# TensorE's loop is cut at another place, and one matmul group is moved behind another, in a state-space mixer kernel

## The chip, the cores and the metric

The kernel runs on one core of one Trainium2 chip. Its time is the device time in microseconds (us) of one launch. The kernel before takes 4619.97 us, the median of three runs (4616.38 to 4631.64). The core has five engines: TensorE (PE for its matmuls, PEld for its weight loads), VectorE (DVE), ScalarE (ACT), GpSimd (POOL) and SyncE (SP, which issues the DMAs). Each engine runs its own stream of instructions; they meet at semaphores only.

## The reference

Input `u` is 4 sequences of 4096 tokens with 512 features, float32. Per token:

```
xn   = layernorm(u)
z, x, B, C, dt, A, trap, angles = split(xn @ W_in.T)        # 32 heads of 32, state size 64
B, C = rotate(rms(B)+B_bias, angles), rotate(rms(C)+C_bias, angles)   # one bias a head
h_t  = a_t * h_(t-1) + x_t (outer) g_t*dt_t*B_t             # per head, a 32 x 64 state
y_t  = h_t . C_t + D * x_t
out  = u + (y * silu(z)) @ W_out.T + mlp(xn)                # mlp: a 64-wide middle with 16 units each
```

The recurrence runs over all 4096 tokens of each sequence.

## The kernel before, in words

**Tiling.** The recurrence is computed in chunks of 128 tokens: `n_iter` = 32 chunks, each with the 4 sequences side by side (512 columns). Inside a chunk the 32 heads are taken in 8 groups of 4 (`NG` = 8). The state of all heads stays in on-chip memory from chunk to chunk.

**Stages of a chunk.** A chunk has two stages on every engine. `main(it)` works through the 8 groups; on TensorE each group g has these steps, in the order of lines 1198 to 1239:

- `products(2g+1)` (L1117): C times B for the first two sequences, in 64 small matmuls of 64 rows by 32 columns;
- `rotate(g+1, 0, 0)` (L1180): the rotated bias of the next group's B, two matmuls into PSUM, which VectorE adds to the shared part (`head`, L819);
- `project(gp0, ...)` (L1087): the next group's x, 12 matmuls of 512 columns;
- `to_heads(g-1)` (L1162), not in group 0: 16 matmuls with a 64-column tile that turn features into the state's update of the group before. It waits for `fs_ok` (ScalarE, L609) and, ahead of it, `gate_ok` (VectorE). VectorE's `update_state` (L869) waits for it;
- `rotate(g+1, 0, 1)`: the same as the first rotate for C. It waits for `head_ok` of the first;
- `outputs(2g+1)` (L1136, L1145): 16 and 16 matmuls;
- `products(2g+2)`, `turn_x` (L1152), `rotate(g+1, 1, 0)`, the projection of z, `rotate(g+1, 1, 1)`, `outputs(2g+2)`, and the features (L1237, 8 matmuls).

In the last group, transposes of the next chunk's normalised input (`turn_u`, L1192) stand in place of the projections and rotations. In VectorE's stream of a group stand, in order: `scores` (L846), `head`, in groups 1 and 2 statistics of the next chunk's input (L781, which waits for the DMA `xn<-in_u_dram`), in groups 5 and 6 its normalisation, `head`, `update_state`, `combine` (L860, L863).

`tail(it)` then does two things interleaved: it projects the next chunk's time steps, B, C, angles and middle layer and its first x and z, and it multiplies this chunk's y with `W_out` (L1250, L1251, L1258) and stores it. Its first step is `project(cA, C_DTA)` (L1281), its last `project(gp1, DI)` (L1336).

**The loop.** `loop` (L278 to L286) writes on each engine: `tail(0)`, then a hardware loop over chunks 1 to 31 whose body is `main(it)`, `tail(it)`, then `main(32)`, `tail(32)` written out. The loop's closing instruction is a COMPARE_BRANCH (L282) that jumps back to the head, where a BRANCH_PREFETCH_HINT stands. On TensorE the jump so stands between the projection of z at the end of the tail and `products(1)` of the next chunk. All engines use this loop; ScalarE has its own form of it with `tables` ahead of `main` (L730 to L738). Semaphore counts, not the loops, order the engines against each other.

Of the kernel before, what the change touches and what calls it, by code (L numbers as in the profile page):

```python
# [36 lines left out]
NG = NH // HG  # L37
# [74 lines left out]
def mixer(nc, u, w_in, w_out, w_ffn, pcols, bout, mh_bias, consts, out, n_iter):  # L112
    with ExitStack() as ctx:
# [96 lines left out]
        def head_bank(g, q, which):  # L210

            return dA if g == 0 and which else dB

        def feat_bank(g):

            return gp1 if g == NG - 1 else gp0
# [10 lines left out]
        def const(name, rows=slice(0, P)):  # L227
            a, n = CC[name]
            return cst[rows, a:a + n] if a < N_KEEP else bshare[rows, a - N_KEEP:a - N_KEEP + n]
# [48 lines left out]
        def loop(eng, main, tail):  # L278

            tail(0, False, True)  # L280
            if n_iter > 1:
                with nc.Fori(1, n_iter, engines=bass.OrderedEngineSet([eng.engine]), hint_back_edge=True) as it:  # L282
                    main(it, True)
                    tail(it, True, True)
            main(n_iter, False)
            tail(n_iter, True, False)  # L286
# [793 lines left out]
        def _(pe):  # L1080
            mm = nc.tensor.matmul

            def project(bank, c0):

                for k in range(KD):
                    for i, (w, x) in enumerate(((w_hi, x_hi), (w_hi, x_lo), (w_lo, x_hi))):
                        m = mm(bank[:, :], w[:, k, c0:c0 + P], x[:, k, :], start=(k == 0 and i == 0),  # L1087
                               stop=(k == KD - 1 and i == 2))
                return m
# [11 lines left out]
            def products(it, n):  # L1101

                g, i = (n - 1) // 2, (n - 1) % 2
                pe.wait_ge(s_mul.sem, s_mul.at(it, n - 1))
                if n == 1:
                    pe.wait_ge(gw_ok.sem, gw_ok.at(it, 1))
                if i == 0:
                    pe.wait_ge(head_ok.sem, head_ok.at(it, 4 * g + 4))
                    pe.wait_ge(ft_ok.sem, ft_ok.at(it, 1))
                pe.sem_inc(pe_step, 1)  # L1110
                for b in range(2):
                    for q in range(2):
                        for j in range(2):
                            r = rows_of(j, b)
                            tok = (2 * i + b) * T
                            for part in range(0, T, T // 4):
                                m = mm(cbank[j ^ b][part:part + T // 4, (2 * q + j) * T:(2 * q + j + 1) * T],  # L1117
                                       bh[r, g % 2, q, tok + part:tok + part + T // 4], ch[r, g % 2, q, tok:tok + T],
                                       start=True, stop=True, skip_group_check=True)
                m.then_inc(cb_mm.sem, 1)  # L1120
# [28 lines left out]
            def turn_x(it, g):  # L1149
                pe.wait_ge(xt_ok.sem, xt_ok.at(it, g + 1))  # L1150
                for b in range(NB):
                    m = nc.tensor.transpose(gp0[:, b * P:(b + 1) * P], x_t[:, g % 2, b * T:(b + 1) * T], const("ident"))  # L1152
                m.then_inc(tr_mm.sem, 1)

            def to_heads(it, g):

                pe.wait_ge(fs_ok.sem, fs_ok.at(it, g + 1))
                into = gp1[:, 0:256].rearrange("p (q b d) -> p q b d", q=2, b=NB)
                for e in range(2):
                    for h in range(HG):  # L1160
                        q, j = h // 2, h % 2
                        m = mm(into[rows_of(j, e), q, e::2, :], mh[:, g * HG + h, :], fs[:, e::2, HD * h:HD * h + HD],  # L1162
                               start=True, stop=True, skip_group_check=True)
                m.then_inc(h_mm.sem, 1)

            def rotate(it, g, q, which):

                k = 4 * g + 2 * q + which
                if g:
                    pe.wait_ge(head_ok.sem, head_ok.at(it, k))  # L1170
                elif q:
                    pe.wait_ge(head_ok.sem, head_ok.at(it, k - 1))
                elif which:
                    pe.wait_ge(s_ok.sem, s_ok.at(it, 2))
                else:
                    pe.wait_ge(ms_ln.sem, ms_ln.at(it, 1))
                into = head_bank(g, q, which)[:, :].rearrange("p (c e t) -> p c e t", c=2, e=2)
                angles = trig[0:NR, :].rearrange("p (c e t) -> p c e t", c=2, e=2)
                for e in range(2):
                    m = mm(into[:, :, e, :], rot[0:NR, which, 2 * g + q, e:e + 2, :].rearrange("p j n -> p (j n)"), angles[:, :, e, :],  # L1180
                           start=True, stop=True, skip_group_check=True)
                m.then_inc(rot_mm.sem, 1)

            def turn_u(n, k):

                pe.wait_ge(normed.sem, normed.at(n, NB))
                if k == 2:
                    pe.wait_ge(ms_ln.sem, ms_ln.at(n - 1, 1))
                if k == 3:
                    pe.wait_ge(lo_ok.sem, lo_ok.at(n, 1))  # L1190
                for b in range(NB):
                    m = nc.tensor.transpose(xt_bank[k][:, b * T:(b + 1) * T], xn[:, b, k * P:(k + 1) * P], const("ident"))  # L1192
                m.then_inc(xt_mm.sem, 1)

            def main(it, pre):
                n = it + 1
                for g in range(NG):
                    products(it, 2 * g + 1)
                    if g:
                        pe.wait_ge(fs_ok.sem, fs_ok.at(it, g))  # L1200
                    else:
                        pe.wait_ge(xs_ok.sem, xs_ok.at(it, 2))
                    if g + 1 < NG:
                        rotate(it, g + 1, 0, 0)
                        project(gp0, (g + 1) * P).then_inc(x_mm.sem, 1)
                    elif pre:
                        turn_u(n, 0)
                    if g:
                        pe.wait_ge(gate_ok.sem, gate_ok.at(it, g + 1))
                        to_heads(it, g - 1)  # L1210
                    if g + 1 < NG:
                        rotate(it, g + 1, 0, 1)
                    outputs(it, 2 * g + 1)
                    products(it, 2 * g + 2)
                    if g + 1 < NG:
                        turn_x(it, g + 1)
                        rotate(it, g + 1, 1, 0)
                    if g + 1 < NG:
                        pe.wait_ge(gate_ok.sem, gate_ok.at(it, g + 1))
                        pe.wait_ge(state_ok.sem, state_ok.at(it, g))  # L1220
                        project(gp1, DI + (g + 1) * P).then_inc(z_mm.sem, 1)
                        rotate(it, g + 1, 1, 1)
                    elif pre:
                        pe.wait_ge(state_ok.sem, state_ok.at(it, g))
                        for k in range(1, KD):
                            turn_u(n, k)
                    outputs(it, 2 * g + 2)

                    if g + 1 < NG:
                        pe.wait_ge(xs_ok.sem, xs_ok.at(it, 2 * g + 4))  # L1230
                    else:
                        pe.wait_ge(state_ok.sem, state_ok.at(it, g))
                        if pre:
                            pe.wait_ge(lo_ok.sem, lo_ok.at(n, 2))
                    pe.wait_ge(ft_ok.sem, ft_ok.at(it, 1))
                    for b in range(NB):
                        m = mm(feat_bank(g)[0:NF, b * P:(b + 1) * P], feat_t[:, b, :], xs[:, g % 2, 1, b, :], start=True,  # L1237
                               stop=True, skip_group_check=True)
                    m.then_inc(f_mm.sem, 1)
# [97 lines left out]

            pe.wait_ge(loaded, 16 * n_loads)
            pe.wait_ge(ind_ready, 4)
            loop(pe, main, tail)  # L1340


_OUTS = [((4, 4096, DM), 'float32')]
# [48 lines left out]
```

## Time and profile before

| | |
|---|---|
| median of 3 runs | 4619.97 us (4616.38 to 4631.64) |
| the profiled execution's own time | 4630.63 us |
| its span, first to last instruction | 4628.8 us |
| busy share PE, PEld, DVE, ACT, POOL | 95%, 61%, 83%, 69%, 43% |
| chain that ended last | PE 85%, DVE 6%, issue 5%, ACT 2%, DMA 1%, SPq 1% |
| mean granted TensorE clock | 0.990 |
| mean DMA rate | 100 GB/s |

A busy share is the engine's busy time over the span. "issue" in the chain or as a releaser is time in which the engine waited for nothing that the profile shows. The queue's own instructions (semaphores, registers, branches) are marked by a q after the engine's name, as PEldq for TensorE, and are not counted as busy.

### The profile page before, as it was taken

To read this page: it belongs to the slowest core of one execution; us is meant where nothing else is said; L and a number is where in the kernel's file an instruction comes from. 1 tells how busy PE (TensorE), PEld (TensorE's weight loads), DVE (VectorE), ACT (ScalarE), POOL (GpSimd) and SP (SyncE) were. 2 spreads that over 40 slices of the span, in tenths; PEclk is the share of its full clock that TensorE was granted. 3 is DMA by queue.
4 is the path that set the end of the run, shared out by engine and by line. 5 is a ranking of instruction groups with operands and counts; after the bars stand their busy time and mean duration, and the time that the engine had idled before them with its cause. 6 is when DMAs were issued, how large, how long until landed. Compare 5 with 4: busy or idle time off the path is not lost.

```text
span 4628.8 us, 178465 instructions
## 1 busy us (share of the span) xinstructions
PE 4389.0 (95%) x70336; PEld 2834.3 (61%) x70336; DVE 3846.5 (83%) x6716; ACT 3176.3 (69%) x7560; POOL 1986.9 (43%) x1676
## 2 busy tenths in 40 slices
PE   1899999999999999999999999999999999999999
PEld 0566666666665666666666666666666666666666
DVE  6888888888888888888888888888888888888886
ACT  3676677676676666776676776777767667767675
POOL 2443344443445333444344454433444344444334
PEclk9999999999999999999999999999999999999999
DMA  3333323333223333233332233332233332233322
GB/s 112 95 119 103 98 69 98 121 117 97 95 71 107 119 103 98 71 96 121 112 99 96 73 108 121 107 99 82 84 114 119 103 98 70 97 121 112 98 83 77
DMA packets 364242, 460.89 MB, mean 100 GB/s; under 512 B 15267, under 2 KB 277667, under 8 KB 362915
## 3 DMA queue, kind: packets, MB, share of 16 engines
q1 hardware_dynamic: 363622, 450.86, 30.2%
q8 instruction: 605, 9.91, 0.9%
q14 instruction: 15, 0.12, 0.0%
HBM read 413.05 MB, written 37.75 MB: 97 GB/s over the span
## 4 chain that ended last, share of the span: by engine, by line
PE 85%; DVE 6%; issue 5%; ACT 2%; DMA 1%; SPq 1%; DVEq 0%; ACTq 0%; POOL 0%
PE bank L1087 30%; PE bank L1117 9%; PE four L1180 6%; PE bank L1237 5%; PE four L1258 5%; PE four L1136 5%; PE four L1251 5%; PE four L1250 5%; PE four L1145 4%; PE bank L1162 3%; PE bank L1152 3%; DVE ld L846 2%; ACT ld L545 1%; PE four L1096 1%; DVE arena L830 1%
## 5 line engine op out<-in xcount | busy, mean ns | idle before, releaser
L545 ACT ACTIVATE ld<-ld,gw 128x128 f32<-128x128 f32 x3072 | 936.0, 389 | 57.3 <-POOL ld L472 53.5
L1087 PE MATMUL bank<-x_hi,w_hi 128*128 128x512 f16 x2304 | 878.9, 381 | 7.1 <-DVE yc L1027 5.3
L1087 PE MATMUL bank<-x_lo,w_hi 128*128 128x512 f16 x2304 | 876.5, 380 | 0.0
L1087 PE MATMUL bank<-x_hi,w_lo 128*128 128x512 f16 x2304 | 875.8, 380 | 0.0
L487 POOL TENSOR_TENSOR state<-state,dec 128x256 f32<-128x256 f32 x256 | 162.0, 633 | 1160.0 <-PE four L1145 1150.4
L846 DVE TENSOR_TENSOR ld<-bank,ld 128x512 f32<-128x512 f32 x768 | 492.8, 683 | 168.3 <-PE bank L1117 168.2
L472 POOL TENSOR_SCALAR_AFFINE_SELECT ld<-ld 128x1024 f32<-128x1024 f32 x384 | 433.2, 1136 | 461.7 <-DMA ld<-cum_all 461.7
L1117 PE MATMUL bank<-arena 64*32 64x128 f32 x32768 | 596.2, 276 | 35.8 <-DVE arena L819 18.8
L560 ACT ACTIVATE sig<-bank,scales 128x512 f32<-128x512 f32 x256 | 175.8, 687 | 547.6 <-PE bank L1087 547.3
L1117 PEld LDWEIGHTS bank<-arena 64*32 64x32 f32 x32768 | 485.5, 107 | 86.5 <-issue 60.1
L819 DVE SCALAR_TENSOR_TENSOR arena<-four,scales,cshare 128x512 f32<-128x512 f32 x512 | 381.0, 744 | 163.5 <-PE four L1180 163.5
L494 POOL TENSOR_TENSOR res<-res,bout_bc 128x512 f32<-128x512 f32 x128 | 180.3, 1409 | 748.5 <-DMA res<-in_u_dram 748.5
L819 DVE SCALAR_TENSOR_TENSOR arena<-four,scales,bshare 128x512 f32<-128x512 f32 x512 | 381.1, 744 | 102.9 <-PE four L1180 101.8
L1250 PE MATMUL four<-wo_hi,arena_r 128*128 128x512 f32 x1024 | 422.7, 413 | 0.9 <-ACT arena_r L577 0.9
L458 POOL TENSOR_SCALAR arena<-x_t,pc 128x512 f32<-128x512 f32 x256 | 406.9, 1590 | 0.0
L1251 PE MATMUL four<-wo_r,arena_r 128*128 128x512 f32 x1024 | 403.8, 394 | 0.0
L1180 PE MATMUL four<-trig_h,rot 98*128 98x256 f16 x2048 | 389.5, 277 | 8.3 <-DVE rot L1065 6.7
L1087 PEld LDWEIGHTS bank<-x_hi,w_lo 128*128 128x128 f16 x2304 | 225.3, 98 | 276.2 <-issue 5.3
L1087 PEld LDWEIGHTS bank<-x_hi,w_hi 128*128 128x128 f16 x2304 | 225.4, 98 | 233.0 <-issue 15.4
L1087 PEld LDWEIGHTS bank<-x_lo,w_hi 128*128 128x128 f16 x2304 | 226.6, 98 | 213.0 <-issue 3.5
L461 POOL TENSOR_TENSOR arena<-arena,yc 128x512 f32<-128x512 f32 x256 | 326.4, 1275 | 67.7 <-DVE yc L863 48.9
L554 ACT ACTIVATE x_t<-bank,scales 128x512 f32<-128x512 f32 x256 | 175.9, 687 | 258.4 <-PE bank L1087 249.8
(169 smaller groups left out, 8938.0 us busy)
## 6 DMA issues: line engine op xcount, KB each, us to landing
ld<-cum_all SPq DMA_DIRECT2D x384, 512.0 KB, 4.2
ecum<-ecum_all SPq DMA_DIRECT2D x256, 256.0 KB
arena<-cum_all SPq DMA_DIRECT2D x128, 512.0 KB, 6.6
xn<-in_u_dram SPq DMA_DIRECT2D x32, 1024.0 KB, 10.4
res<-in_u_dram SPq DMA_DIRECT2D x128, 256.0 KB, 5.6
out_dram<-res SPq DMA_DIRECT2D x128, 256.0 KB, 2.1
arena<-in_w_in_dram SPq DMA_DIRECT2D x4, 1216.0 KB, 8.9
wo<-in_w_out_dram SPq DMA_DIRECT2D x1, 2048.0 KB
```

Source lines behind the costliest of these rows:

```text
L458: nc.gpsimd.tensor_scalar(y[:, g, :], x_t[:, g % 2, :], col("D", g), None, ALU.mult).then_inc(dx_ok.sem, 1)
L461: nc.gpsimd.tensor_tensor(y[:, g, :], y[:, g, :], yc[:, :], ALU.add).then_inc(ysum_ok.sem, 1)
L472: nc.gpsimd.affine_select(out=v, in_=v, compare_op=ALU.is_ge, fill=BARRED, base=0, pattern=[[0, 2 * HG], [1, T]], channel_multiplier=-1).t ...
L545: e = nc.scalar.activation(v, v, ACT.Exp, bias=gw[:, 2 * i + b, h:h + 1])
L819: nc.vector.scalar_tensor_tensor(out=dst[:, g % 2, q, :], in0=bank[:, :], scalar=bias_down, in1=base[:, :], op0=ALU.mult, op1=ALU.add).the ...
L846: m = nc.vector.tensor_tensor(v, bank[:, :].rearrange("p (q j t) -> p q j t", q=2, j=2), v, ALU.mult)
L1087: m = mm(bank[:, :], w[:, k, c0:c0 + P], x[:, k, :], start=(k == 0 and i == 0), stop=(k == KD - 1 and i == 2))
L1117: m = mm(cbank[j ^ b][part:part + T // 4, (2 * q + j) * T:(2 * q + j + 1) * T], bh[r, g % 2, q, tok + part:tok + part + T // 4], ch[r, g % ...
L1136: mm(ybank[i][rows, b * T:(b + 1) * T], xs[:, g % 2, 0, 2 * i + b, rows], decay(n)[:, h, b * T:(b + 1) * T], start=True, stop=True, skip_g ...
L1180: m = mm(into[:, :, e, :], rot[0:NR, which, 2 * g + q, e:e + 2, :].rearrange("p j n -> p (j n)"), angles[:, :, e, :], start=True, stop=Tru ...
L1250: mm(bank[:, :], y_hi[k][:, tok:tok + T], wo_hi[:, k, :], start=(k == 0), stop=False)
L1251: mm(bank[:, :], y_hi[k][:, tok:tok + T], wo_r[:, k, :], start=False, stop=False)
```

## The change

There are two edits, both in TensorE's stream. In `main`, `rotate(it, g + 1, 0, 1)` moves ahead of `to_heads` and of the wait for `gate_ok`. And TensorE no longer calls `loop`: it runs `tail(0)` and `main(1)` written out, then a hardware loop over 1 to 30 whose body is `tail(it)`, `main(it + 1)`, then `tail(31)`, `main(32)`, `tail(32)` written out. The sequence of the matmuls is the same but for the first edit. The other engines keep their loops.

```
@@ main, TensorE
                     elif pre:
                         turn_u(n, 0)
+                    if g + 1 < NG:
+                        rotate(it, g + 1, 0, 1)
                     if g:
                         pe.wait_ge(gate_ok.sem, gate_ok.at(it, g + 1))
                         to_heads(it, g - 1)
-                    if g + 1 < NG:
-                        rotate(it, g + 1, 0, 1)
                     outputs(it, 2 * g + 1)
@@ end of TensorE's block
             pe.wait_ge(loaded, 16 * n_loads)
             pe.wait_ge(ind_ready, 4)
-            loop(pe, main, tail)
+            tail(0, False, True)
+            for it in range(1, min(n_iter, 2)):
+                main(it, True)
+            if n_iter > 2:
+                with nc.Fori(1, n_iter - 1, engines=bass.OrderedEngineSet([pe.engine]), hint_back_edge=True) as it:
+                    tail(it, True, True)
+                    main(it + 1, True)
+            if n_iter > 1:
+                tail(n_iter - 1, True, True)
+            main(n_iter, False)
+            tail(n_iter, True, False)
```

## Rows read from the trace of the kernel before

**Rows 1.** The page's first part: busy time, share, instructions by engine.
```profile
PE 4389.0 (95%) x70336; PEld 2834.3 (61%) x70336; DVE 3846.5 (83%) x6716; ACT 3176.3 (69%) x7560; POOL 1986.9 (43%) x1676
```
**Rows 2.** TensorE's waits: waiting line, releaser, us in total, times, longest.
```profile
PE four L1145 <- issue: 66.3, 31, 3.0
PE four L1136 <- DVE ld L846: 24.2, 66, 1.4
PE bank L1117 <- DVE arena L819: 18.8, 31, 0.7
PE bank L1117 <- issue: 17.0, 31, 1.5
```
**Rows 3.** Timeline, TensorE, start of a chunk's groups: start, us, instruction, idle before.
```profile
1962.81 0.61 PE L1180 MATMUL four<-trig_h,rot 98*128 98x256 f16 x4
...
1966.42 1.15 PE L1117 MATMUL bank<-arena 64*32 64x128 f32 x64 [0.42 <-issue]
...
1975.68 0.38 PE L1087 MATMUL bank<-x_hi,w_lo 128*128 128x512 f16 x1
1975.90 0.38 PE L1180 MATMUL four<-trig_h,rot 98*128 98x256 f16 x2
...
1976.79 0.42 PE L1145 MATMUL four<-arena,state 64*32 64x128 f32 x8
1979.42 0.65 PE L1145 MATMUL four<-arena,state 64*32 64x128 f32 x8 [2.21 <-issue]
```
**Rows 4.** Line 282, the loop: count, duration ns min/median/max.
```profile
L282 PEldq BRANCH_PREFETCH_HINT  x31: 40/40/50, 122.6 to 4359.9; - x31
...
L282 PEldq COMPARE_BRANCH  x31: 88/3478/3787, 268.9 to 4496.7; - x31
L282 DVEq COMPARE_BRANCH  x31: 55/61/90, 270.2 to 4498.0; - x31
```
**Rows 5.** The page's DMA queues, whole execution: packets, MB, share.
```profile
q8 instruction: 605, 9.91, 0.9%
```
**Rows 6.** DMA queues, one chunk (1962.4 to 2103.5).
```profile
q8 instruction: 19, 0.31, 0.9%
```
**Rows 7.** DMA queues, 1965.9 to 1967.2; from 1967.2 to 1976.4 it has none.
```profile
q8 instruction: 1, 0.02, 5.3%
```
**Rows 8.** DMA queues, 1976.4 to 1978.
```profile
q8 instruction: 1, 0.02, 5.1%
```
**Rows 9.** Timeline, TensorE, after the loop's end at 4496.7, group 1.
```profile
4512.10 0.44 PE L1117 MATMUL bank<-arena 64*32 64x128 f32 x13
4514.07 1.06 PE L1117 MATMUL bank<-arena 64*32 64x128 f32 x51 [1.53 <-issue]
```
**Rows 10.** Timeline, TensorE, end of a chunk's groups and start of its tail.
```profile
2064.53 0.45 PE L1145 MATMUL four<-arena,state 64*32 64x128 f32 x16
2064.91 1.11 PE L1237 MATMUL bank<-arena,feat_t 128*97 128x128 f32 x8
2065.86 0.38 PE L1087 MATMUL bank<-x_hi,w_hi 128*128 128x512 f16 x1
```
**Rows 11.** Line 781, VectorE's statistics: its idle time, us, times.
```profile
  DMA xn<-in_u_dram: 11.9, 6
```
**Rows 12.** Timeline, VectorE, one chunk's statistics that waited.
```profile
2126.69 1.29 DVE L781 BATCH_NORM_STATS2 stats<-xn 128x6 f32<-128x512 f32 x2 [3.01 <-DMA xn<-in_u_dram]
```
**Rows 13.** Timeline, TensorE, behind that wait.
```profile
2129.04 0.39 PE L1180 MATMUL four<-trig_h,rot 98*128 98x256 f16 x2 [1.06 <-DVE arena L819]
```
**Rows 14.** Timeline, TensorE, around features to states in group 1.
```profile
1985.79 0.38 PE L1087 MATMUL bank<-x_lo,w_hi 128*128 128x512 f16 x1
1986.01 0.38 PE L1087 MATMUL bank<-x_hi,w_lo 128*128 128x512 f16 x1
1986.32 0.69 PE L1162 MATMUL bank<-feat,mh 97*64 97x64 f32 x16
1986.93 0.39 PE L1180 MATMUL four<-trig_h,rot 98*128 98x256 f16 x2
1987.26 0.65 PE L1136 MATMUL four<-ld,arena 128*32 128x128 f32 x16
```
**Rows 15.** Windows: busy of PE, PEld, DVE, ACT, POOL; granted clock, DMA share, GB/s.
```profile
1979.30:1982.70 3.40, 3.28 (x48) 2.60 (x53) 1.51 (x3) 0.64 (x2) 3.11 (x4) 0.50 1.08 402
268.90:4496.70 4227.80, 4104.34 (x65942) 2655.09 (x65941) 3556.56 (x6271) 2959.55 (x7077) 1828.12 (x1560) 0.99 0.31 100
```

## The prediction

> **What bounds the kernel.** I read the page's busy times first: TensorE works 4389 of 4628.8 us [rows 1], so whatever moves the time has to shorten or lengthen TensorE's own stream. Next its waits [rows 2]. The largest has no releaser: 31 times, once a chunk, TensorE idles 2.14 us in the middle of `outputs(2)`, and nothing that the kernel computes is late. A second wait without a releaser, 0.55 us, stands 31 times ahead of `products(1)`, just behind the loop's jump. Third, the timeline of a chunk's start shows both [rows 3]: 0.42 us at 1966.42, 2.21 us at 1979.42.
>
> **Both are waits for instructions.** The jump itself takes TensorE's queue 3.48 us (median), VectorE's 0.061 us [rows 4]. TensorE's instructions come by DMA in packets: 605 of them, 9.91 MB, so 16 KB each [rows 5], and 19 a chunk [rows 6]. In the chunk shown one lands just as the jump is over [rows 7], none in the next 9 us, and the next starts at the stall [rows 8]. How many instructions a packet holds follows from two stalls. I count a matmul as two (weight load and matmul) and add the queue's own instructions from the trace. From the loop's head to the stall are 220 matmuls, one weight load and 20 of the queue's: 461. The body has 2198 matmuls and 162 others: 4558. After the loop's last, untaken branch TensorE stalls once more, in `products(3)` of group 1, after 13 of 64 matmuls and one more weight load [rows 9]: 472 + 10 + 2 + 27 = 511 instructions on. From stall to stall: 4558 - 461 + 511 = 4608 = 18 x 256. So a packet has 256 instructions and both stalls lie on a packet's first instruction. The head is then in slot 512 - 461 = 51 of its packet, the stalled packet is the second after it, and the branch (head + 4557) is in slot 0: the very first instruction of its packet.
>
> The page "Runtime: NRT & Kernel Launch" of the Trainium skill (section Instruction fetch mechanics) gives 16 KiB blocks of 256 instructions as well; the count above does not need it.
>
> **Edit 1, the loop.** `main(1)` is now written out ahead of the head. Written-out code needs fewer register instructions: `main(32)` has 85 queue instructions where a loop body's main has 139. With the four more that `turn_u` needs I get 3960 + 89 = 4049, so the new head is at 51 + 4049 = 4100, slot 4, and the branch at 4 + 4557, slot 209.
>
> Removed: the stall in `outputs(2)`. Idle 2.14 us counts from the modelled end of a matmul; the next would have started some 0.25 us before that end, so 2.39 x 31 = 74 us. The wait at `products(1)`: 17 us. The stall after the loop [rows 9]: 1.8 us, since two packets behind the new branch lies in the tail, among 512-column matmuls.
>
> Added, the second-packet stall. All the stalls seen (31 in the loop's body, the first of them with no jump before it, and the one after the loop) hit the second packet behind head or branch. In the new layout it starts 512 - 4 = 508 instructions after the head: 459 are head and tail, so it falls 49 into `products(1)`, about its 24th of 64 matmuls. Those take 17 ns each (1.15 us for 64 [rows 3]), so no queued work covers it. Bounds: 0 if it does not occur or is covered, 3.5 us (the jump's duration) above; I take the nearest row, 2.39, a little less as DMA is quieter there: 2.3 x 30 = 69 us. So this stall moves rather than goes.
>
> Added, the jump. It comes behind the features matmuls. There TensorE's queue is not ahead: `outputs(16)` wait for VectorE, and the features start 0.38 us after their last part and last 0.95 us to the projection [rows 10]. In the old place 12 projections and 4 rotates, 3.5 us of work, hid most of the 3.5 us. Bounds: 0, and 3.0 us (3.5, plus 0.5 from branch to first matmul, less the 1.0 us of features). What decides is whether the target's packet is there in time. The head carries a prefetch hint [rows 4]; in the old layout it gained nothing, and the branch as first instruction of its packet explains that: nothing in that packet runs before it from which a load could start. In slot 209 there are 209 instructions, some 4 us, of lead. That is an inference, not a row. I take 0.1 us x 29 = 3 us.
>
> Against it speaks the Trainium skill, same page and section: a taken branch whose target is not in the window of two blocks forces a fetch before execution goes on. The trace before agrees (3.48 us). By that rule alone the jump stays at 3.5 us; that is rival A.
>
> Added, a shift of the DMAs. SP issues the chunk's loads when `products(1)` is over. The old stall came after that and gave them 2.4 us of grace; the new one comes before. VectorE's statistics waited for the input in 6 places, 11.9 us in all [rows 11]; a wait of 3.01 us [rows 12] cost TensorE 1.06 us at the next rotate [rows 13], so some 1.3 to 2 us are slack. I take 0.2 us a chunk, 6 us (bounds 0 and 30).
>
> Nothing else: the matmuls are the same, their semaphores too, and the loop's register instructions run in the queue beside matmuls.
>
> **Edit 2, the order.** Projections start 0.22 us apart, but `to_heads` starts 0.31 us after the last one [rows 14], and a rotate starts 0.22 us after it [rows 3]. The 0.09 us comes with the change of tile, 128 to 64 columns. Rotate to `outputs` (0.33 us for two rotates that start 0.11 us apart) has the same 0.09 us. Old order: 128, 64, 128, 32 columns, three changes; new: 128, 64, 32, two. Saved 0.093 x 6 groups x 32 = 18 us. The direct step from 64 to 32 columns is in no undisturbed row; the bounds are no gain and 0.19 us a group (36 us). VectorE's second `head` comes 0.7 us earlier and `update_state` 0.3 us later; `combine` behind them waits for `outputs`, which come earlier. The wait of `products(11)` for VectorE (18.8 us, [rows 2]) hangs on `combine` and stays. The page "TensorEngine Tiling (Array Packing)" of the Trainium skill, Key Properties, says that changing the tiling mode drains TensorE; the rows price it at 0.09 us.
>
> **Sum.** 4630.6 - 74 - 17 - 2 + 69 + 3 + 6 - 18 = 4598 us for the profiled execution. That one was 10.7 us above the median, so 4587 us against 4619.97 (-0.7%).
>
> **Rivals.**
> A. The jump is not prefetched. It ends on the slow side. Each of 29 jumps leaves TensorE idle 3.0 us instead of 0.1: +84 us. And the clock: after the stall at 1979 the granted clock was 0.50 for 3.4 us (1.2 instead of 2.4 GHz, [rows 15]); in the loop as a whole it was 0.99, about a third to a half of the stalls. The same behind longer stalls costs 1.7 us each in half of them, +25 us. 4696 us. For it: every taken jump of TensorE cost 3.5 us in spite of the hint. Against it: slot 0. It decides from about 0.7 us of idle a jump on.
> B. The jump is prefetched and the second-packet stall is hidden: because the skipped packet is the first behind the head when the target is there in time (instruction 252 of the tail, under 3.5 us of queued 512-column matmuls), or because my count of `main(1)` is off by 5 or more downwards, which puts the head before a packet's end. Then -69 - 6, and the half clock behind the stall goes, some -20: 4492 us. Against it: entry, jumps and exit all skip the second.
> C. Jump not prefetched, stall hidden: 4696 - 69 - 6 - 25 = 4596 us.
> D. Edit 2 does nothing (a drain that I mis-assign): 4605 us instead of 4587; inside the first case's own range.
>
> **Chances.** Forecast case 0.47, with its own range 4565 to 4608; A 0.24; B 0.2; C 0.07; something else 0.02. A measurement of this kernel can tell 0.3%, 14 us, from no change. Faster (under 4606): 0.47 x 0.9 + 0.2 + 0.04 = 0.66; same 0.09; slower 0.25. The range leaves out half of B and the top of A: 4500 to 4702.
>
> **What would show it.** COMPARE_BRANCH on TensorE well under 1 us in the median (A: 3.5) and no idle "issue" of more than 0.3 us at the first projection of the tail. No issue wait at L1145; instead one at L1117 of about 2.2 us, 30 times, with the row of `products(1)` cut after some 23 matmuls; in B there is none. 18 instruction packets a chunk instead of 19. The chain rotate, to_heads, outputs of a group 0.09 us shorter. More idle of VectorE behind `xn<-in_u_dram`. The forecast is wrong if the jump shows 3 us of idle, or if the stall at L1117 is missing.

## The result, and the profile after

The changed kernel takes 4554.3 us (median of four runs, 4552.49 to 4554.88). The kernel before, run beside it, takes 4618.18 us (4613.62 to 4631.64). The ratio is 0.9856, with a 95% interval of 0.9835 to 0.9877: 64 us or 1.4% less. The forecast was 33 us less. The direction was right and the time lies inside the forecast's own range of 4500 to 4702, but outside the narrower range given for its likeliest case (4565 to 4608). The gain is twice the one forecast.

The profiled run took 4554.34 us, its span is 4552.5 us. The page's busy times (against [rows 1]), its instruction queue (against [rows 5]) and its chain by engine:

```profile
PE 4356.6 (96%) x70336; PEld 2836.5 (62%) x70336; DVE 3850.2 (85%) x6716; ACT 3173.7 (70%) x7560; POOL 1978.0 (43%) x1676
...
q8 instruction: 576, 9.44, 0.8%
...
PE 75%; DVE 10%; issue 6%; DMA 4%; ACT 3%; SPq 2%; DVEq 0%; ACTq 0%; POOL 0%
```

The profiled span fell by 76.3 us. TensorE's busy time fell by 32.4 of them (4389.0 to 4356.6), its idle time by 43.9. There are 29 instruction packets fewer, one for each of the new loop's 29 taken jumps. TensorE's waits (waiting line, releaser, us in total, times, longest) say where the idle time went; they answer [rows 2]:

```profile
PE bank L1117 <- issue: 35.9, 58, 1.2
PE four L1136 <- DVE ld L846: 25.6, 72, 1.4
...
PE bank L1117 <- DVE arena L819: 19.5, 30, 0.7
...
PE four L1180 <- issue: 2.0, 1, 2.0
```

The 66.3 us at L1145 are gone, and so are the 15.5 us ahead of `products(1)` (30 of the 31 waits in the row of 17.0 us; the 31st is the stall after the loop, [rows 9]). In their place stand 35.9 us at L1117, in 58 short waits. Issue waits went from 83.3 us to about 38, and that is the whole fall of the idle time. The waits for VectorE hardly moved. The two profiled executions are not equally typical: that of the kernel before took 4630.63 us, 12 us more than its median, at a granted clock of 0.990, where 13 other executions of it had 0.991 to 0.995. So 76.3 us of span stand for 64 us of the medians.

The jump, line 1344 in the new kernel (count, duration in ns min/median/max; against [rows 4]):

```profile
L1344 PEldq BRANCH_PREFETCH_HINT  x30: 36/36/45, 226.1 to 4241.4; - x30
...
L1344 PEldq COMPARE_BRANCH  x30: 88/362/474, 364.8 to 4379.2; - x30
```

It fell from 3.48 to 0.36 us. TensorE's timeline (start, us, instruction, idle before) from the end of the groups over the jump to the tail, and then through the first groups of a chunk; against [rows 10], [rows 3] and [rows 14]:

```profile
2025.03 0.45 PE L1145 MATMUL four<-arena,state 64*32 64x128 f32 x16
2025.41 1.12 PE L1237 MATMUL bank<-arena,feat_t 128*97 128x128 f32 x8
2026.36 0.38 PE L1087 MATMUL bank<-x_hi,w_hi 128*128 128x512 f16 x1
...
2067.50 1.16 PE L1117 MATMUL bank<-arena 64*32 64x128 f32 x64
...
2079.28 0.65 PE L1117 MATMUL bank<-arena 64*32 64x128 f32 x29
2080.56 0.84 PE L1117 MATMUL bank<-arena 64*32 64x128 f32 x35 [0.62 <-issue]
...
2083.94 0.38 PE L1087 MATMUL bank<-x_hi,w_lo 128*128 128x512 f16 x1
2084.15 0.38 PE L1180 MATMUL four<-trig_h,rot 98*128 98x256 f16 x2
2084.47 0.69 PE L1162 MATMUL bank<-feat,mh 97*64 97x64 f32 x16
2085.08 0.64 PE L1136 MATMUL four<-ld,arena 128*32 128x128 f32 x16
2085.66 0.45 PE L1145 MATMUL four<-arena,state 64*32 64x128 f32 x16
2085.90 0.65 PE L1117 MATMUL bank<-arena 64*32 64x128 f32 x26
2086.70 0.85 PE L1117 MATMUL bank<-arena 64*32 64x128 f32 x38 [0.16 <-issue]
```

Three things are to be seen. The jump lies between 2025.41 and 2026.36, and the projection starts 0.95 us after the features, as it did in the kernel before where nothing jumped. `products(1)` at 2067.50 runs through all its 64 matmuls, where I had forecast a stall at the 24th. The stall is in `products(3)` instead, behind 29 matmuls, and it is 0.62 us long; a second one, 0.16 us, follows in `products(4)`. Over all chunks the first comes to 20.0 us of idle time in 29 waits and the second to 14.9 us in 28. Counted from the head these are the fourth and the fifth packet border (instructions 1020 and 1276), not the second.

The clock changed too. The loop's windows (busy of PE, PEld, DVE, ACT, POOL; granted clock, DMA share, GB/s) answer the second of [rows 15]:

```profile
269.00:4496.00 4227.00, 4141.19 (x67352) 2699.22 (x67337) 3616.02 (x6367) 3009.16 (x7216) 1863.04 (x1595) 1.00 0.32 102
```

In the kernel before there are 15 stretches at the granted clock 0.50 (1.2 instead of 2.4 GHz) in the loop, 61 us in all, of the kind of 1979.3 to 1982.7 in [rows 15]; each starts 12.5 to 15 us after a `products(1)`, where the stall is. In the changed kernel there is one in the same window, 3.4 us, behind the stall that follows its loop.

### The profile page after: what moved, and what is told of

The parts are those of the page before. It is cut to its first block, busy times and chain, and to the rows that moved or that the text cites. A ratio compares the mean times of both kernels' runs of the same rounds, so it can differ in the third digit from the quotient of the medians.

```text
span 4552.5 us, 178643 instructions
## 1 busy us (share of the span) xinstructions
PE 4356.6 (96%) x70336; PEld 2836.5 (62%) x70336; DVE 3850.2 (85%) x6716; ACT 3173.7 (70%) x7560; POOL 1978.0 (43%) x1676
## 4 chain that ended last, share of the span: by engine, by line
PE 75%; DVE 10%; issue 6%; DMA 4%; ACT 3%; SPq 2%; DVEq 0%; ACTq 0%; POOL 0%
PE bank L1087 26%; PE bank L1117 8%; PE four L1258 5%; PE four L1251 5%; PE four L1250 5%; PE bank L1237 5%; PE four L1136 4%; PE four L1180 4%; DMA xn<-in_u_dram 4%; DVE ld L846 3%; PE four L1145 3%; PE bank L1162 3%; ACT ld L545 2%; PE bank L1152 2%; DVE arena L830 2%
## 5 line engine op out<-in xcount | busy, mean ns | idle before, releaser
L1117 PE MATMUL bank<-arena 64*32 64x128 f32 x32768 | 610.8, 273 | 55.6 <-issue 35.9
L1117 PEld LDWEIGHTS bank<-arena 64*32 64x32 f32 x32768 | 484.8, 105 | 119.5 <-issue 91.2
## 6 DMA issues: line engine op xcount, KB each, us to landing
xn<-in_u_dram SPq DMA_DIRECT2D x32, 1024.0 KB, 10.4
```

## The experiments

Two theories could explain the missing second-packet stall. **S (slots):** a rule of the sequencer: whichever packet comes second behind a head or a branch is fetched late, and the new place of the head hides it. **C (contention):** the packet is late because its transfer waits behind the burst of loads that SP issues at the start of a chunk, and the slots only decide which border falls in that burst and when the packet is needed. For the jump there was one theory, that the branch's slot in its packet gives the fetch of the target its lead. The texts set off below say what was expected of each run before it ran.

**Each edit alone.** The first kernel has edit 1 with the old order, the second edit 2 with the old loop.

```
# e1_loop_only: the new loop; in the groups the old order
  to_heads(it, g - 1)
  rotate(it, g + 1, 0, 1)
# e2_order_only: loop(pe, main, tail) as before; in the groups the new order
  rotate(it, g + 1, 0, 1)
  to_heads(it, g - 1)
```

> Edit 1 alone: the loop cut in front of the tail, the old order of rotate and to_heads. Theory: the loop carries nearly all of the 64 us. The jump's cost falls from 3.48 to about 0.4 us, the stall of 2.14 us idle at L1145 is replaced by two short ones at L1117 (0.9 and 0.65 us), and the half-clock stretches of about 30 us go. Then 4562 to 4572 us. Rival: the order of the matmuls carries the part above my forecast (31 us more than forecast); then this kernel stays at about 4590.

> Edit 2 alone, the old loop. The saved change of tile is 0.093 us in 6 groups of 32 chunks, 18 us; VectorE-bound places (in front of products of group 5, features of groups 1 and 3) can take back up to 0.25 us a chunk. Expected 4600 to 4610 us, the stall at L1145 as before. Rival: it brings more than 30 us (4585 or less), since VectorE's second head comes 0.7 us earlier.

Both came as expected. Edit 1 alone took 4567.28 us against 4614.02 (0.9902, 0.9883 to 0.9921): 47 us less, at a granted clock of 0.996. Edit 2 alone took 4601.01 us (0.9976, 0.9964 to 0.9987): 13 us less, clock 0.991. The two together make 60 of the 64 us, so they add up within the intervals. Edit 2 leaves the jump as it was and the stall at L1145 nearly so (61.6 us). Its effect is in TensorE's busy time: 4373.7 us with edit 1 alone, 4356.6 with both.

**The cut or the slots.** The old cut and the old order, with only the place of the loop's head moved to slot 4 of its packet, as the new kernel has it; and the same with the new order.

```
# e3_before_slot4, e7_order_slot4: in loop()
-  with nc.Fori(1, n_iter, ..., hint_back_edge=True) as it:
+  with nc.Fori(1, n_iter, ..., hint_back_edge=True,
+               head_slot={eng.engine: 4} if eng is nc.tensor else None) as it:
```

> The old kernel, cut of the loop and order of matmuls unchanged; only the loop's head is placed in slot 4 of its 256-instruction packet instead of slot 51, so that the branch stands in slot 209 instead of 0. If the slot of the branch decides the jump's cost, COMPARE_BRANCH falls from 3.48 to about 0.4 us and the 17 us ahead of products(1) go; the stall moves from L1145 to L1117 of group 1 (508 instructions after the head, where the kernel before had 1.5 us idle after its loop). About 4570 to 4590 us. If the place of the cut decides, nothing changes: 4618 us, 3.48 us a jump.

> The old cut of the loop, the new order of rotate and to_heads, and the head in slot 4: everything of the change but the cut itself. Theory: the cut is worth nothing but its slot, so this is as fast as the changed kernel, 4564.5 - 13 = 4551 us (within 0.3% of 4554). Rival: the new cut brings something of its own, then this is slower by more than 10 us.

The first took 4564.53 us (0.9898, 0.9878 to 0.9917), 5 us under the lower end of what was expected, the second, run beside a kernel before at 4614.56, took 4554.83 us (0.9872, 0.9853 to 0.9891). The changed kernel has 4554.3. So the new cut is worth nothing that can be measured: all that edit 1 gains comes from the slots into which it happens to push TensorE's instructions. The branch is in slot 209 in these two; in the changed kernel, whose body has 4566 instructions, it is in slot 4 + 4565, slot 217. The jump of the first of them, at the old place:

```profile
L282 PEldq COMPARE_BRANCH  x32: 88/357/382, 120.4 to 4427.9; - x32
```

And its waits (lines are one further down there):

```profile
PE bank L1118 <- issue: 27.1, 49, 2.0
PE four L1137 <- DVE ld L847: 26.7, 72, 1.4
PE bank L1118 <- DVE arena L820: 20.1, 31, 0.7
```

No wait at `outputs(2)` is left, with the jump still ahead of `products(1)`.

**The opposite: the new cut with a bad slot.** The changed kernel with its head in slot 43, which puts the branch in slot 0.

```
# e4_after_slot43: the new loop
+  head_slot={pe.engine: 43}
```

> The changed kernel with the head of TensorE's loop in slot 43, which puts the branch (4565 instructions on) in slot 0 of its packet; nothing else differs. If the branch's slot decides, each jump costs TensorE's queue 3.5 us again, and in the new place nothing queued hides it: 3.0 us of idle ahead of the tail's first projection in 29 chunks, 87 us, and half-clock stretches behind many of them, up to 25 us: 4640 to 4670 us. That is also the price of my rival A. If the place of the cut protects the jump, it stays at 0.4 us and the time near 4554.

It took 4685.63 us (1.016, 1.0139 to 1.018): slower than both kernels, above the 4640 to 4670 expected, and 10 us from the 4696 us of rival A. The jump and what it costs, from the queue's rows and the timeline of one turn:

```profile
L1344 PEldq COMPARE_BRANCH  x31: 87/3589/3833, 226.6 to 4508.8; - x31
```

```profile
2079.69 1.11 PE L1237 MATMUL bank<-arena,feat_t 128*97 128x128 f32 x8
2083.77 0.60 PE L1087 MATMUL bank<-x_hi,w_hi 128*128 128x512 f16 x1 [2.96 <-issue]
```

The idle time is the 3.0 us that rival A priced. TensorE waits 82.4 us in 29 places for it, and 24 stretches at half clock (85 us) follow. I had priced the half clock at up to 25 us; half of 85 us is 43, which is room for what the time lies above the forecast. This is the same program as the fast one but for the head's slot. So the slots decide, and not the place of the cut. The bodies of the two cuts differ by 8 instructions only, so the branch's slot and the head's always move together, and no run separates them: that it is the branch's is my reading.

**Where else the head could stand.** By S, a head in slot 128 (old cut, new order) or 166 (new cut) puts the second packet where queued work covers it.

```
# e8_order_slot128: as e7_order_slot4, with slot 128
# e9_after_slot166: as e4_after_slot43, with slot 166
```

> As the run before, with the head in slot 128. Theory contention: a packet asked for during SyncE's burst lands some 13 us after the groups' start whenever it was asked for. Packet borders are then at instructions 128, 384 and 640 of the groups; 384 is asked for before the burst, 640 is needed some 13.3 us in, in the x projection of group 1, behind 512-column matmuls. So the two stalls at L1117 (27 to 36 us in all) nearly go, at most 10 us of issue waits stay: 4515 to 4530 us. Theory second packet: the border at 384, the second behind the head, stalls, by 2 us a chunk: 4600 us or more.

> The changed kernel, head in slot 166: packet borders at instructions 136, 392 and 648 of the groups, branch in slot 123. Theory contention: as for slot 128 of the old cut, 4515 to 4530 us, no issue wait at L1117 over 10 us in all, and the jump still 0.4 us with 123 instructions of lead. Theory second packet: the second border behind the head now lies in the tail, and the first in the tail too, so it also expects no stall; this run tells only about the size and the lead of the jump.

Both missed: 4707.2 us (1.0218, 1.0189 to 1.0247) and 4679.2 us (1.0137, 1.0114 to 1.016). The jumps, the branch in slot 77 and in slot 123; first the one, then the other kernel:

```profile
L282 PEldq COMPARE_BRANCH  x32: 88/2176/2815, 120.3 to 4567.7; - x32
```

```profile
L1344 PEldq COMPARE_BRANCH  x31: 87/579/1860, 229.1 to 4512.6; - x31
```

With slot 0 at 3.48 and 3.59 us and slots 209 and 217 at 0.36 these make a graded series, as a lead would. But the time went elsewhere. The waits of the kernel with slot 166, and a stall of it on the timeline:

```profile
PE bank L1087 <- issue: 115.4, 53, 4.5
...
PE bank L1152 <- issue: 16.0, 18, 1.5
```

```profile
2131.11 0.38 PE L1087 MATMUL bank<-x_hi,w_lo 128*128 128x512 f16 x1
2135.43 0.39 PE L1087 MATMUL bank<-x_hi,w_hi 128*128 128x512 f16 x1 [3.94 <-issue]
```

The packet that is late here is the fourth behind the head, in the projections. That refutes S: there is nothing about the second. It stands some 390 instructions behind the start of the groups; in the kernel with slot 128 the late one stands 384 behind (97.7 us in 28 waits, 3.5 us each), in the kernel before 461 (2.1 us each), in the changed kernel 554 (0.62 us in the row above). The sooner such a packet is needed, the longer TensorE waits for it, as if it always came at one time. The traces bear that out: counted from the start of `products(1)`, the stall ends at a median of 12.9 to 13.2 us in the kernel before, in the changed one and with the head in slot 4, 43 or 128, and at 11.7 us with it in slot 166, while the data loads start at about 1.3 us. I had expected no stall in these two runs since I took the packet as asked for ahead of the burst. The borders before it are passed some 2 us into the groups, when the burst has begun, so it probably was not; no trace shows the request itself.

**The burst moved.** The kernel before, with SP starting its loads one step later, so that the packet of L1145 goes ahead of them. TensorE's instructions and their slots are the same.

```
# e5_before_late_burst: SP, ahead of the chunk's loads
-  sp.wait_ge(cb_mm.sem, cb_mm.at(it, 1))
+  sp.wait_ge(cb_mm.sem, cb_mm.at(it, 2))
```

> The old kernel with one change on SyncE: the loads of a chunk's start wait for the second products of group 0 instead of the first, so they start some 4 us later. Theory contention: the packet that stalls L1145 was asked for in time and waited behind these loads (no instruction packet starts for 9 us from their start on); with the loads later it lands in time, the 66 us of idle at L1145 and the half clock behind it go: 4520 to 4550 us, unless the later loads make VectorE wait more for the input. Theory second packet: the packet is simply not asked for until it is needed, whatever the loads do: the stall stays at 2 us or more and the time at 4618.

The stall at L1145 is gone from the waits altogether; other waits took its place, further on. TensorE reaches `outputs(2)` as soon as before (L1145 10.4 us after `products(1)` in both), so nothing ahead of it hides the stall. TensorE's waits, then VectorE's:

```profile
PE four L1180 <- ACT feat L609: 125.8, 32, 4.2
...
PE bank L1117 <- issue: 15.8, 30, 0.9
```

```profile
DVE stats L781 <- DMA xn<-in_u_dram: 125.6, 32, 6.8
```

The time was 4756.76 us (1.0311, 1.0278 to 1.0344), where 4520 to 4550 were expected. The loads themselves come 5 us late in each chunk: TensorE waits 125.8 us for ScalarE in 32 places where it had waited 66 at L1145, and its busy time is 41 us longer (4429.8 against 4389.0), at a granted clock of 0.979 with some 30 stretches at half speed in its loop. On the mechanism the run is plain, since it changes nothing in the instructions. The packet of `outputs(2)` that started 10 us after `products(1)` in the kernel before [rows 8] starts 6 us after it here. The DMA queues, first a stretch of 1.5 us ahead of the burst (products(1) of that chunk starts at 2019.76) and then one inside it:

```profile
q8 instruction: 1, 0.02, 3.7%
...
q1 hardware_dynamic: 1797, 1.91, 94.9%
```

The first row is of 2025.0 to 2026.5, the second of 2026.4 to 2034.4, which has no instruction packet at all. In the changed kernel the burst looks the same. DMA queues from 2068.9 to 2077.7, where no row of the instruction queue stands, and from 2077.7 to 2079.0:

```profile
q1 hardware_dynamic: 2046, 2.21, 88.4%
...
q1 hardware_dynamic: 279, 0.41, 98.6%
q8 instruction: 1, 0.02, 5.6%
```

For 9 us, in which the 16 DMA engines move 251 GB/s of loads, no instructions come; then one packet, for the stall at 2080.56. With the run above, this shows C: the data loads hold the packet. Slots only choose its border. What it is in the loads that holds it is not shown. It is not their rate alone: when the packet does start, the engines are as busy with data as before (98.6% against 88.4%).

**Less in the burst, and a later border.** By C, as I read it, a lighter burst or a border that is needed later should take the rest of the waits. The residual loads (two of 256 KB) went behind group 0's loads on SP, in the changed kernel and in the kernel before; and the changed kernel's head went to slot 212, which moves the borders by 48 instructions. One kernel has both.

```
# e11_after_res_late, e12_res_late_slot212, e13_before_res_late: SP
-  for b in range(2): (wait for stored[b]; load res[:, b, :])      # ahead of the input's load
   for g in range(NG - 2):
+      if g == 1:
+          for b in range(2): (wait for stored[b]; load res[:, b, :])
# e10_after_slot212, e12_res_late_slot212: the new loop
+  head_slot={pe.engine: 212}
```

> The changed kernel, head in slot 212: packet borders at instructions 90, 346 and 602 of the groups (41, 297, 553 in the changed kernel), branch in slot 169. Theory contention: 346 is asked for when 90 is passed, which is still before SyncE's burst (136 and 128 in slots 166 and 128 were too late and cost 4 us); 602 is asked for inside the burst and lands some 13 us in, 0.4 us after TensorE reaches it instead of 0.9. The packet behind it lands in time. 4535 to 4550 us, with under 25 us of issue waits at L1117. If a request at 90 is already too late, the stall is 3 to 4 us a chunk at L1087 or L1180 and the time 4650 to 4680.

> The changed kernel with one change on SyncE: the two loads of the residual (0.5 MB), first needed in group 2, are issued behind the first group's loads instead of inside the burst. Theory contention: the burst is shorter by 0.5 MB, 1.3 to 1.7 us at 300 to 400 GB/s, so the packet that stalls L1117 lands before it is needed: of the 35.9 us of issue waits at L1117 at most 15 us stay, VectorE waits less for the input: 4520 to 4540 us. Theory second packet or any cause in the instruction stream alone: L1117 waits as before and the time stays at 4554.

> Both: residual loads behind the first group, head in slot 212. If both work on the same stall, the sum is less than its parts: 4515 to 4535 us and issue waits at L1117 under 5 us. If slot 212 is too late for its packet, 4640 or more.

> The kernel before (head in slot 51, branch in slot 0, old order) with the two residual loads of 0.5 MB issued behind the first group's loads. A dose of the cause: theory contention says the packet that stalls L1145 starts when the burst drains, so a burst shorter by 0.5 MB (1.3 to 1.7 us at 300 to 400 GB/s) shortens each of the 31 stalls from 2.14 us to 0.5 to 1 us and thins out the half-clock stretches behind them: 66 us of idle at L1145 become 15 to 35, the time 4560 to 4585 us. The jump's 3.48 us stay. If the stall is of the instruction stream alone, 66 us and about 4614 us stay.

None of the four came as expected. The head in slot 212 took 4571.79 us (0.9913, 0.9897 to 0.9928), 17 us more than the changed kernel, where 4535 to 4550 were expected. Its waits:

```profile
PE four L1136 <- DVE ld L846: 32.2, 84, 1.4
PE bank L1117 <- issue: 26.1, 38, 2.3
```

Waits for instructions fell by 10 us, and waits for VectorE rose by 7; VectorE in turn waits 81.3 us for the input (57.8 in the changed kernel). The stall of the fourth border shrank as planned (20.0 to 9.5 us), that of the fifth grew (14.9 to 16.8). The residual loads moved in the changed kernel gave 4548.77 us (0.9858, 0.984 to 0.9875):

```profile
PE four L1137 <- DVE ld L847: 34.8, 82, 1.4
...
PE bank L1118 <- issue: 21.3, 28, 1.6
```

That is the fastest kernel here, but by 5 us only, its runs (4542.95 to 4551.31) lie close to the changed kernel's, and 4520 to 4540 were expected. The stall that the edit was aimed at hardly moved (20.0 to 18.0 us, its packet at 10.4 us after `products(1)` instead of 10.5); what fell is the one of the fifth border, 14.9 to 2.5 us. Over half of what the instructions gave back went to waits for VectorE (25.6 to 34.8). Both edits together took 4562.69 us (0.9895, 0.9877 to 0.9912) with 29.0 us of issue waits at L1118, where 4515 to 4535 and under 5 were expected. In the kernel before the move did nothing: 4611.01 us (1.0003, 0.9992 to 1.0014), where 4560 to 4585 were expected. Its wait at L1145 (there one line further down), and below it the same wait with edit 2 alone:

```profile
PE four L1146 <- issue: 58.3, 31, 2.5
```

```profile
PE four L1145 <- issue: 61.6, 31, 2.5
```

The kernel before has 66.3 us. Edit 2 changes nothing in the loads and its 61.6 us differ by 5, so these 8 us may be no effect of the move. The packet starts a median of 10.0 instead of 10.3 us after `products(1)`. By my expectation that speaks against C. But the dose did not change. The DMA queues of one chunk, from 0.8 to 10.0 us after `products(1)`, first the kernel before, then with the residual loads moved:

```profile
q1 hardware_dynamic: 1896, 2.02, 88.9%
```

```profile
q1 hardware_dynamic: 1910, 2.05, 82.8%
```

The next loads simply moved up, and in the chunks compared as much data flows ahead of the packet as before. So this run and the two like it say only that the residual loads are not what holds it. My reading is that loads issued ahead of the packet's request hold it (SP issues 2.3 MB between 1.3 and 4 us after `products(1)` and the residual from 4.3 us on); no run separates that. How much of the early loads has to go before the packet comes in time stays open.

## Why the prediction was right in direction and half in size

**The jump: right.** I took slot 209 for prefetched and put 0.1 us a jump against bounds of 0 and 3.0. It is 0.36 us in the queue and 0 on the path (2025.41 to 2026.36 in the timeline). Slot 0 as the reason that the hint did nothing was an inference; with the head in slot 43 the 3.59 us were back at the new place, so the slots are the reason, be it the branch's or the head's. The body is 8 instructions longer than I counted, which puts the branch in slot 217 and not 209; 0.36 us in either. The page "Runtime: NRT & Kernel Launch" of the Trainium skill (section Instruction fetch mechanics) says that a taken branch whose target lies outside the two-page window forces a fetch before execution goes on. Here that held for a branch in slot 0 and, in part, in slot 77 (2.18 us); at 0.36 us it did not.

**What is removed: right but for the exit.** The 66.3 us at L1145 (0.3 us are left) and the wait at `products(1)` are gone. The row of 17.0 us has 30 jumps in it and not 31; its last 1.5 us are the stall after the loop, which I so counted twice. That stall is not gone: it came at a rotate, where I had it covered by 512-column matmuls, and lasts longer than the 1.53 us of before. The end of the loop on TensorE's timeline, against [rows 9]:

```profile
4434.32 0.28 PE L1180 MATMUL four<-trig_h,rot 98*128 98x256 f16 x1
4436.58 0.28 PE L1180 MATMUL four<-trig_h,rot 98*128 98x256 f16 x1 [1.98 <-issue]
```

It has C's sign: between 4425 and 4434 no instruction packet starts, and the data queue has this row in the DMA queues:

```profile
q1 hardware_dynamic: 2171, 2.46, 98.3%
```

**The second-packet stall: the step that failed.** "All the stalls seen hit the second packet behind head or branch" was true of the kernel before, and I read a rule from it. The size, the place and the reason came out wrong. The term was 2.3 x 30 = 69 us at the 24th matmul of `products(1)`, where nothing stalls. Measured in the same way, from start to start of neighbouring matmuls, the stalls are 27.8 us in `products(3)` and 22.7 us in `products(4)`, together 50 us (35.9 us as idle time). 31 of the 32 instances I had were on one border of one layout, and all of them lay in a burst of loads (between 4504 and 4511, ahead of the stall after the loop, no instruction packet starts either), so they could not separate "second packet" from "packet that is needed while the loads run". The profile would have told: [rows 7] and [rows 8] have no instruction packet for 9 us, and I did not ask which DMAs filled those 9 us. With C I would have placed the packets of the new layout on the chunk's timeline: the late one is needed 554 instructions into the groups instead of 461, and the stall shrinks. Rival B (4492 us) had it fully hidden; the truth lies between.

**The half clock: left at nothing, worth some 20 us.** This is the second step that failed. I kept it unchanged since I moved the stall one for one. With stalls under 1 us the stretches at half clock nearly went (61 to 3.4 us in the loop). What the other terms leave of the profiled difference is some 20 us (below); 0.5 x 58 us = 29 is the ceiling. That is an estimate from what is left over. In the medians it is less, since the profiled execution of the kernel before had more half clock than most. I had the price for rival A (+25 us for longer stalls) and did not apply it downwards to the forecast case.

**The rest.** Edit 2: 13 us of 18 in the time, 17 of 18 in the busy time (4373.7 to 4356.6). From the last projection to the first `outputs` matmul are 1.14 us (2083.94 to 2085.08), where [rows 14] have 1.25; the change of tile from 64 to 32 columns costs no more than the others. The shift of the DMAs: VectorE's wait for the input grew as I said, from 11.9 to 57.8 us, since the loads start as soon as ever and nothing holds VectorE back any more; TensorE's waits for VectorE grew by 2 us, not 6. 18 packets a chunk: right.

**The sum.** In the profiled spans the fall was 76.3 us and the forecast 32.6 (4598 against 4630.6). Of the 44 us between them 19 are the stall's term (50 us instead of 69), some 20 the clock, 3 the jump and 4 the shift of the DMAs; against them stand 3 to 4 us for the stall after the loop and 1 for edit 2. The forecast also carried the 10.7 us by which the profiled execution of the kernel before was above its median over to the new kernel, whose executions lie within 3 us (clock 0.996 to 0.997). The range held because rival B stretched it downwards: that the time lies in it is no merit of the mechanism.

## What to carry to other kernels

When an engine idles on "issue" once a turn of a loop, find the packet borders: count instructions from the loop's head, and look in the instruction queue's rows when the packet came and which data loads ran before it. A change that only shifts code can gain or lose more than what it edits (the head's slot alone took 50 us from the kernel before and put 131 us on the changed one), so compare two versions of a loop with head and branch in the same slots before believing that a new cut or order is worth something. A stall that sits at one place in every turn is one observation, not thirty.

## What the runs showed of the hardware that I had not expected

TensorE's hinted backward jump costs by where head and branch stand in their packets of 256 instructions: 3.48 to 3.59 us with the branch in slot 0, 2.18 in slot 77, 0.58 in slot 123, 0.45 in slot 169 and 0.36 in slots 209 and 217. The row of slot 169, which is of the kernel with the head in slot 212:

```profile
L1344 PEldq COMPARE_BRANCH  x31: 88/448/478, 226.2 to 4393.6; - x31
```

Instruction packets wait for data: none started for about 9 us in a burst of loads that moved 220 to 273 GB/s, though a packet is only 16 KB; with the same loads issued 5 us later the packet started at 6 us instead of 10. The same page of the Trainium skill (Instruction fetch mechanics) calls the cost of crossing a packet's border mostly hidden; outside the bursts the traces agree (16 of the 18 borders of a chunk have no wait in the changed kernel); for a packet asked for in one they don't, with waits of up to 4.8 us.
